# Head pairs of an attention layer laid over four row groups and arranged four banks at a time, with a new order of work

### What is the reference?

```python
xn = _layernorm(x, axis=-1)                       # x: (1, 2048, 128)
qkv = xn @ Wqkv + bqkv                            # H, D = 16, 8
q, k, v = split of qkv into (B, S, H, D)
scores = jnp.einsum('bthd,bshd->bhts', q, k * softmax_scale)
attention = jax.nn.softmax(scores + causal_mask, axis=-1)
context = jnp.einsum('bhts,bshd->bthd', attention, v)
x = x + (context @ Wout + bout) + ffn0(xn)        # ffn0: 128 -> 512 -> 128, ternary weights
x = x + linear_attn1(xn1) + ffn1(xn1)             # layer 1: attentions and 8 experts, split over the cores
```

### Which lines change?

Columns of the projection weights are permuted so that head pair `a` lies in row group `a % 4`. Arrangements become either four pairs in four row groups and four banks at once, or two pairs and two banks. Only the first two pairs of the first queries and keys are arranged in the front; all others become events of the plan, the pairs that the first job reads ahead of the rest. ScalarE does all copies home in the place of ScalarE and VectorE. The work on the bounds of the ternary weights goes from the plan's side work to the front. The values' products go to the end of the side work. The plan's model multiplies TensorE's durations by 1.7 until the first scores. The late query chunks are staged by four transfers in the place of two.

```diff
+def stage_spread_parts(sp, rows_of, parts_dram, chunk, staged):
+    spread = parts_dram.rearrange("(l h b d) r t -> h b (d r) l t", h=2, b=2, d=D)
+    for side in range(2):
+        for half in range(2):
+            home = rows_of(half, slice(64 * half, 64 * half + SCORE_ROWS), chunk)
+            sp.dma_start(home[:, 4 * side:4 * side + 4], spread[side, half]).then_inc(staged, 16)
...
     def take(act, e):
+        home = ks[:, 0:2, columns_of(TOKENS[0])] if e else qs[:, TOKENS[0], 0:2, :]
         act.wait_ge(arranged, 2 * e + 2)
-        act.copy(home_of(e), ps[:, 4:6, :]).then_inc(taken_by_act, 1)
+        act.copy(home, ps[:, 4 + 2 * e:6 + 2 * e, :]).then_inc(taken, 1)
...
-    def arrange(pe, e, bank, through=None):
-        home, pair = divmod(e, len(PAIRS))
-        key = ARRANGED[home]
+    def arrange(pe, key, pairs, bank, through=None):
...
         for r in range(3):
-            for m, a in enumerate(PAIRS[pair]):
-                these = slice(32 * (a // 2), 32 * (a // 2) + 32)
+            for m, a in enumerate(pairs):
+                these = slice(32 * (a % 4), 32 * (a % 4) + 32)
                 if r == 0 and through:
                     through(m)
-                ins = pe.matmul(ps[:, bank(m), :], tables[these, y, r, a % 2, :], source[these, r, :], start=(r == 0), stop=(r == 2),
+                ins = pe.matmul(ps[:, bank(m), :], tables[these, y, r, a // 4, :], source[these, r, :], start=(r == 0), stop=(r == 2),
                                 skip_group_check=True)
...
         subtract_middle(dve, 1)
-        take(1)
         subtract_high(dve, 2)
-        take(3)
+        bounds_of_weights(dve)
         subtract_middle(dve, 2)
-        take(5)
-        take(7)
...
         arrangement(0)
+        transposes(3)
         arrangement(1)
-        transposes(3)
-        for e in range(2, 2 * len(PAIRS)):
-            arrangement(e)
...
-    ONES = 3000
+    ONES, COLD = 3000, 1.7
...
+    def cold(self):
+        return 1 if self.scored or not self.slow else Clock.COLD
...
-ARRANGED = ((0, 3), (1, 3), (1, 2), (1, 1), "gap", (1, 0))
-PAIRS = ((0, 2), (4, 6), (1, 3), (5, 7))
-M1_SEEN = 16
+FIRST_PAIRS, SECOND_PAIRS, OTHER_PAIRS = (0, 1), (2, 3), (4, 5, 6, 7)
+ARRANGED = (((1, 2), FIRST_PAIRS), ((0, 3), OTHER_PAIRS), ((1, 1), FIRST_PAIRS), ((0, 3), SECOND_PAIRS), ((1, 3), OTHER_PAIRS),
+            ("gap", FIRST_PAIRS), ((1, 3), SECOND_PAIRS), ((1, 0), FIRST_PAIRS), ((1, 2), OTHER_PAIRS), ((1, 2), SECOND_PAIRS),
+            ((1, 1), OTHER_PAIRS), ((1, 1), SECOND_PAIRS), ("gap", OTHER_PAIRS), ("gap", SECOND_PAIRS), ((1, 0), OTHER_PAIRS),
+            ((1, 0), SECOND_PAIRS))
+M1_SEEN = 15
...
-         ("low", 4, 0, 0, 690, (9,)), ("gap_low", 0, 0, 0, 690, (10,)), ("bounds", 0, 0, 0, 2000, ()),
-         ("m1", 0, 400, 0, 280, ()), ("value", 0, 860, 0, 690, ()), ("value", 1, 860, 0, 690, ()), ("flat", 5, 900, 630, 0, ()), ("value", 2, 860, 0, 690, ()),
-         ("value", 3, 860, 0, 690, ()), ("flat", 6, 900, 630, 0, ()), ("flat", 7, 900, 630, 0, ()),
-         ("clear", 0, 0, 0, 500, (21,)))
+         ("low", 4, 0, 0, 690, (9,)), ("gap_low", 0, 0, 0, 690, (10,)), ("m1", 0, 400, 0, 280, ()),
+         ("flat", 5, 900, 630, 0, ()), ("flat", 6, 900, 630, 0, ()), ("flat", 7, 900, 630, 0, ()),
+         ("value", 0, 860, 0, 690, ()), ("value", 1, 860, 0, 690, ()), ("value", 2, 860, 0, 690, ()), ("value", 3, 860, 0, 690, ()),
+         ("clear", 0, 0, 0, 500, ()))
...
+    def staged(key, n):
+        if plan.homes and (key[0] != "q" or key[1] == ORDER[0]):
+            if n:
+                return exped, plan.at["arrange", last_keys, len(HOMES[-1][1]) - 1] + 1
+            steps = [e for e, (home, pairs) in enumerate(plan.homes) if home == key and pairs[0] == 0]
+            return (exped, plan.at["arrange", steps[0], 1] + 1) if steps else None
         return {"q": q_staged, "k": k_staged}[key[0]][key[1]]
```

More of the change, by code:

```diff
@@ L141, in layer0_front @@
         core.sem(f"gap_{n}") for n in ("made", "high", "rested", "middle", "split"))
-    arranged, taken_by_act, taken_by_dve, late_chain, late_split = (
-        core.sem(f"p0_{n}") for n in ("arranged", "taken_by_act", "taken_by_dve", "late_chain", "late_split"))
+    arranged, taken, late_chain, late_split = (
+        core.sem(f"p0_{n}") for n in ("arranged", "taken", "late_chain", "late_split"))
     stored = [core.sem(f"p0_stored{m}") for m in range(U - LATE)]
@@ L184, in scalar @@
         take(act, 0)
+        columns(act, 3)
         parts_of(act, 2)
-        take(act, 2)
-        columns(act, 3)
-        take(act, 4)
+        take(act, 1)
         middle_of(act, 2)
-        take(act, 6)
     def flat_of(act, u):
@@ L284, in late_transfers @@
         sp.wait_ge(stored[m], STORED)
-        stage_parts(sp, rows_of[0], q_parts_dram[:, :, columns_of(n)], n, q_staged[n])
+        stage_spread_parts(sp, rows_of[0], q_parts_dram[:, :, columns_of(n)], n, q_staged[n])
     def late_splits(pool, m):
@@ L351, in normalise @@
                                   ALU.subtract, ALU.mult).then_inc(tok_ready, 1)
-        def take(e):
-            dve.wait_ge(arranged, 2 * e + 2)
-            dve.tensor_copy(home_of(e), ps[:, 6:8, :]).then_inc(taken_by_dve, 1)
         statistics(0)
@@ L423, in all_moved @@
         dve.wait_ge(moved, U)
+        dve.wait_ge(v_moved, NC)
+        dve.wait_ge(m1_moved, 1)
     def projection(pe, u):
@@ L449, in side @@
                 "gap_middle": {"scalar": gap_middle_part}, "gap_low": {"vector": gap_low_part},
-                "bounds": {"vector": bounds_of_weights},
                 "value": {"tensor": lambda pe: value_products(pe, u), "vector": lambda dve: value_move(dve, u)},
@@ L470, in arrangement @@
         def arrangement(e):
[L471 to L474, removed]
+            for ins in arrange(pe, (e, TOKENS[0]), (0, 1), lambda m: 4 + 2 * e + m):
                 ins.then_inc(arranged, 1)
@@ L493, in tensor @@
         pe.wait_ge(high, FRONT)
-        pe.wait_ge(taken_by_act, len(PAIRS))
-        pe.wait_ge(taken_by_dve, len(PAIRS))
+        pe.wait_ge(taken, 2)
     programs = {"sync": sync, "scalar": scalar, "gpsimd": gpsimd, "vector": vector, "tensor": tensor}
@@ L528 @@
                  "special", "ready", "moved", "exped", "clear", "turned", "squared", "turns", "used", "before", "event", "entry", "lifts", "raised",
-                 "arranged", "homes", "sides", "aside")
+                 "arranged", "homes", "sides", "aside", "slow")
     def copy(self):
@@ L539, in copy @@
         other.lifts, other.raised = self.lifts, self.raised
-        other.arranged, other.homes, other.sides, other.aside = self.arranged, self.homes, self.sides, self.aside
+        other.arranged, other.homes, other.sides, other.aside, other.slow = self.arranged, self.homes, self.sides, self.aside, self.slow
         return other
+    def cold(self):
+        return 1 if self.scored or not self.slow else Clock.COLD
     def idle(self):
@@ L559, in rows @@
         begin = max(at, self.half[half])
-        end = begin + columns * Clock.COLUMN + Clock.NARROW
+        end = begin + columns * Clock.COLUMN * self.cold() + Clock.NARROW
         self.half = (end, self.half[1]) if half == 0 else (self.half[0], end)
@@ L565, in whole @@
     def whole(self, mode, at, duration):
-        end = self.begin(mode, at) + duration
+        end = self.begin(mode, at) + duration * self.cold()
         self.issue, self.half = end, (end, end)
@@ L624, in first_state, with home @@
         state.lifts, state.raised = (0,) * LIFTS, 0
-        state.arranged, state.homes, state.sides, state.aside = 0, (), (), 0
+        state.arranged, state.homes, state.sides, state.aside, state.slow = 0, (), (), 0, bool(self.homes)
         return state
-    def home(self, state, key):
-        if key not in self.homes:
+    def home(self, state, n, key):
+        if key[0] == "q" and key[1] != ORDER[0]:
             return self.arrives[key]
-        place = self.homes.index(key)
-        return state.homes[place] if place < len(state.homes) else NEVER
+        if n:
+            return state.homes[-1] if len(state.homes) == len(self.homes) else NEVER
+        for place, (home, pairs) in enumerate(self.homes):
+            if home == key and pairs[0] == 0:
+                return state.homes[place] if place < len(state.homes) else NEVER
+        return self.arrives[key]
     def operands(self, state, n, unit):
-        return max(self.home(state, ("q", self.jobs[n][0])), self.home(state, ("k", unit[2])), self.home(state, "gap") if unit[6] else 0)
+        if not self.homes:
+            return max(self.arrives["q", self.jobs[n][0]], self.arrives["k", unit[2]])
+        return max(self.home(state, n, ("q", self.jobs[n][0])), self.home(state, n, ("k", unit[2])), self.home(state, n, "gap") if unit[6] else 0)
     def keys_there(self, state):
@@ L665, in choices @@
                 at.append((max(in_rows, state.banks[0], self.operands(state, n, unit)), "lift"))
```

(60 more changed lines are left out.)

### What does the profiler show before the change?

One profiled execution on the slowest core, in us unless ns is written; L12 is line 12 of the kernel. 1 busy time (PEld: TensorE's weight loads), 2 busy tenths in 40 slices (PEclk: granted clock), 3 DMA queues, 4 the chain that ended last, 5 costly groups with the idle time before them and its releaser, 6 DMA issues. The chain is left out here.

```text
span 654.6 us, 13476 instructions; the slowest of 8 cores (644.1 to 654.6 us)
## 1 busy us (share of the span) xinstructions
PE 590.8 (90%) x5122; PEld 272.7 (42%) x5122; DVE 489.3 (75%) x1067; ACT 443.3 (68%) x1006; POOL 130.8 (20%) x179
## 2 busy tenths in 40 slices
PE   4799989999999999999999999967886688989598
PEld 2222342324432334334333445533754135565497
DVE  5676779998998988988989877783485778751444
ACT  3565669898999999989899888844135036646242
POOL 4008723101003010110122112355343000000000
PEclk9655699999999999999999999978888558996699
DMA  6000038300000000000003000000349503140000
GB/s 155 2 1 1 8 89 187 50 2 2 2 1 2 2 3 2 2 2 2 3 1 131 2 3 3 2 2 1 68 123 234 115 6 98 38 140 21 0 2 9
DMA packets 27609, 24.69 MB, mean 38 GB/s; under 512 B 6772, under 2 KB 25860, under 8 KB 27284
## 3 DMA queue, kind: packets, MB, share of 16 engines
q1 hardware_dynamic: 23352, 16.48, 10.7%
q10 hardware_dynamic: 4192, 7.34, 3.5%
HBM read 17.64 MB, written 6.03 MB: 36 GB/s over the span
## 5 line engine op out<-in xcount | busy, mean ns | idle before, releaser
L1298 ACT ACTIVATE a_probs<-psum 128x512 f32<-128x512 f32 (+8 forms) x768 | 331.4, 535 | 85.3 <-PE psum L1232 54.8
L1396 DVE TENSOR_REDUCE a_part_max<-psum 128x1 f32<-128x512 f32 (+4 forms) x504 | 325.1, 701 | 52.1 <-PE psum L1175 33.7
L1165 PE MATMUL psum<-ks,queries 48*128 48x512 bf16 (+3 forms) x676 | 177.4, 378 | 16.0 <-issue 7.4
L1226 PE MATMUL psum<-queries,ks 50*128 50x512 bf16 (+15 forms) x896 | 178.5, 321 | 4.9 <-DMA queries<-a_max_rows 3.8
L1248 PE MATMUL psum<-a_probs,values 128*9 128x512 f32 (+15 forms) x1792 | 171.6, 471 | 9.2 <-POOL a_probs L1348 7.0
L1165 PEld LDWEIGHTS psum<-ks,queries 48*128 48x128 bf16 x676 | 48.4, 95 | 138.5 <-DVE a_part_max L1396 94.9
L1226 PEld LDWEIGHTS psum<-queries,ks 50*128 50x128 bf16 x896 | 59.1, 95 | 90.8 <-ACT a_probs L1298 64.9
L1348 POOL TENSOR_SCALAR_AFFINE_SELECT a_probs<-a_probs 128x512 f32<-128x512 f32 x64 | 40.8, 638 | 164.3 <-ACT a_probs L1298 164.1
L1248 PEld LDWEIGHTS psum<-a_probs,values 128*9 128x9 f32 x1792 | 29.7, 89 | 51.1 <-issue 32.8
L1175 PE MATMUL psum<-future,rows 64*128 64x128 bf16 (+2 forms) x384 | 46.1, 222 | 0.0
L1393 DVE CUSTOM_DVE_ANT_0 xn<-psum,xn 128x512 f32<-128x512 f32 x60 | 38.9, 688 | 6.3 <-PE psum L1165 5.3
(11 more groups left out here) (224 smaller groups left out, 621.0 us busy)
## 6 DMA issues: line engine op xcount, KB each, us to landing
ks<-parts SPq DMA_DIRECT2D x8, 384.0 KB, 6.7
queries<-first_q_parts SPq DMA_DIRECT2D x6, 384.0 KB, 5.8
queries<-in_tables ACTq DMA_DIRECT2D x1, 2048.0 KB, 8.2
parts<-parts SPq DMA_DIRECT2D x4, 384.0 KB, 4.4
gates<-in_wg ACTq DMA_DIRECT2D x1, 1536.0 KB, 7.4
ups<-in_wu ACTq DMA_DIRECT2D x1, 1536.0 KB, 7.9
first_q_parts<-p_spare SPq DMA_DIRECT2D x3, 384.0 KB, 6.4
parts<-parts SPq DMA_DIRECT2D x4, 256.0 KB, 4.5
```

The lines of the kernel that those rows point to most:

```text
L1165: ins = pe.matmul(ps[:, bank + b, m * w:(m + 1) * w], qs[rows(half, False), cq, 2 * j + pr, i * P:(i + 1) * P], ks[rows(half, False), 2 * ...
L1226: ins = pe.matmul(bank[:, m, skip:W], ks[rows(half, True), 2 * j + pr, t * P:(t + 1) * P], qs[rows(half, True), cq, 2 * j + pr, skip:W], s ...
L1298: act.activation(probs[:, k % RING, half, prs[0]:prs[-1] + 1, skip:W], ps[:, bank_of(b), :].rearrange("p (h q) -> p h q", h=HB)[:, :, skip:W],
L1396: dve.tensor_reduce(part_max[live, b, :, kc].rearrange("p (h m i) -> p h m i", h=2, m=2)[:, halves[0]:halves[-1] + 1, prs[0]:prs[-1] + 1, ...
```

### What were the times without the change?

| | us |
|---|---|
| median of 3 runs | 657.43 (655.79 to 658.2) |
| profiled execution | 656.36 |
| its span, slowest core | 654.6 (the cores: 644.1 to 654.6) |

### Faster or slower?

The edit cost 1.3% of the run time.

The changed kernel took 662.81 us (median of 5 runs) where the kernel before, run beside it, took 655.79; the ratio is 1.0134 with a 95% interval of 1.0078 to 1.019. It is slower by 1.3%, where faster was forecast. (The ratio is formed from the comparison's runs pair by pair, not from the two medians, whose quotient is 1.011; one of the five runs, 708.87 us with one die at a clearly lower granted clock, is left out of it.)

The account below looks back on a forecast made before the run. The prediction took TensorE, at a low clock, to set the pace in the first hundred microseconds: 657.4 - 7.3 (arranging steps) - 2 (idle time filled) + 3 (waiting at four-bank arrangements) = 651.1 us, range 643 to 659.

Parts of the forecast that it names:

- the main term: Arranging on TensorE in the first hundred microseconds: 54 steps in place of 72, 7.3 us saved at the low clock.
- Four row groups run side by side, so 18 of 72 steps go, 7.3 us.: Arranging on TensorE: if four row groups overlap as two do, 72 steps become 54, saving 7.3 us at the low clock.
- The price of 0.405 us: Time taken for one arranging step on TensorE before the change: 25.5 us busy over 63 steps.
- An earlier first job fills 2 us of TensorE's idle time from 20 to 30 us.: First job can start after two arrangements instead of eight, filling 2 of TensorE's 3.1 us idle from 20 to 30 us.
- Four-bank arrangements give back 3 us by emptying the ring.: Each of six four-bank arrangements empties the whole ring of banks; TensorE waits 0.5 us each for ScalarE's copies, 3 us.
- the ring: The banks that arrangements fill and ScalarE copies out one after the other, at 599 ns each.
- What is saved early reaches the end.: TensorE has hardly any slack up to 400 us, so early savings should reach the kernel's end; no separate size.
- The stretches of low clock can swallow the gain.: Cores differ by 10.5 us with the clock, so a change in low-clock stretches can double or swallow the gain.
- only moved: The values' 4.1 us of products on TensorE were taken to move behind the scores, with no term in the sum.
- The strongest way to the other side, 662 us.: Four matmuls don't overlap, each four-bank arrangement waits some 1.5 us, low clock lasts longer: 662 us; slower overall had 0.13.
- the cost side of the sum: What the forecast gave back against its savings: only 3 us of TensorE's waiting at six four-bank arrangements.

### Why was the prediction wrong?

The forecast was 651 us, between 643 and 659, with the arranging in four row groups as the main term. The kernel took 662.81 us, 1.34% over the kernel before (interval 0.78 to 1.90%).

**The main cause is two hand-overs that the forecast did not look at, each worth about 6 us of the kernel's time.**

*The rows of ones.* The scores subtract the row maxima through two extra rows of their contraction, and two transfers write ones into these rows of the keys. They must come after the last arrangement of keys. The new order puts that arrangement right ahead of the first scores. The transfers, two packets of 32 KB each, land 6.4 to 9.2 us after their issue, depending on the core, where the plan assumes 3, and the row maxima land just behind them. On the slowest core TensorE stands still for 7.0 us (5.5 in the median of the cores, none before), and its granted clock goes from 0.96 (81 to 82 us) to 0.50 (82 to 88 us) and stays at 0.50 to 0.55 up to 96 us, at work again from 88.3 on. Shown from both sides: with the ones of three of the four key chunks sent earlier and the rest small, the changed kernel went from 1.34% to 0.45% over before (657.99 us); with the ones alone made late, the kernel before became 1.12% slower (661.24 us).

*GpSimd beside VectorE.* The bounds of the ternary weights are now taken in the front, so GpSimd starts on the weights at about 26 us and not at 50. VectorE cuts queries, keys and the gap into bf16 parts by subtractions of two operands in SBUF. Of the seven that now fall beside GpSimd's work, four take 1.61 to 1.75 us on the slowest core and the others 0.68 to 0.90, where each takes 0.69 alone. TensorE's arrangements wait for them: its idle time from 30 to 50 us is 4.3 us in the median of the cores, against 1.7 before. VectorE's maxima, which read PSUM, take 0.68 us for 512 columns with GpSimd busy or not. Holding GpSimd back until the last split brought the splits to 0.68 us and the changed kernel from 1.34% to 0.29% over before (657.04 us); moving the bounds back did the same (657.46 us, 0.36%). The rule behind it is in the Trainium skill (SBUF — State Buffer, "SBUF: two separate sides"): VectorE with two SBUF inputs and a GpSimd operation that reads SBUF take one port pair in turn, each for a whole instruction. The trace agrees: a GpSimd operation ran from 33.82 to 35.41 us, and the subtraction that VectorE began at 34.21 ended at 35.96, after 1.75 us. This cause was taken out of the changed kernel in two ways; it was not put into the kernel before.

With both undone the kernel took 654.72 us, ratio 0.9975 (0.9943 to 1.0007): the loss of 1.34% is gone, and no gain is shown in its place. One by one the two gave back 0.9 and 1.0 points, together 1.6; the intervals are too wide to say whether they add up in full.

Point by point:

- *Four row groups run side by side, so 18 of 72 steps go, 7.3 us.* The mechanism held: twelve matmuls, three steps of four banks, took 0.82 us at the upper clock and 1.57 us at the lower. The size was off. Arranging fell from 25.0 to 20.7 us (medians of cores), 4.3 us. The count was the miss: the kernel before did not always go two by two. Where two of its arrangements followed each other they ran four side by side (twelve matmuls in 0.84 us on core 7 at 39.36 us), so it had 66.5 steps and not 72, the changed kernel has 56.5, and 10 steps went, not 18. The price of 0.405 us was near: 4.3 us for 10 steps.
- *An earlier first job fills 2 us of TensorE's idle time from 20 to 30 us.* 0.9 us on the slowest cores (6.89 us busy before, 7.77 after), 1.2 in the median of the cores.
- *Four-bank arrangements give back 3 us by emptying the ring.* Too dear: the longest wait for ScalarE's copies home inside the attention was 1.3 us, once. It was the only cost in the sum; the waits for the rows of ones and for VectorE's subtractions were put at nothing, without a reason. A wait of 1.9 us for the first keys' copy stands ahead of the fourth projection, which was not foreseen.
- *What is saved early reaches the end.* Right, and it cut the other way: from the first to the last product with the values the two kernels take 355.6 and 355.8 us, so the 6.9 us lost ahead of it came through whole.
- *The stretches of low clock can swallow the gain.* Right in kind. With both causes undone the kernel still has 46.1 us of low clock between 20 and 110 us, where it had 39.2 before the change. The first scores come 5.8 us earlier and the first product no earlier: between them the clock is low for 9.7 us, before for none, and the values' matmuls that the new order puts there are 32 in the place of 8. The forecast took these as only moved.
- *The strongest way to the other side, 662 us.* Its time was met, with wrong reasons: four banks did overlap, and the ring cost little; only the longer low clock was so.

The step that failed was the cost side of the sum: it counted what the order removes and fills on TensorE and gave back only 3 us for the ring, and did not ask what each event had been placed ahead of. Two transfers and GpSimd's work had run in slack that the new order took away: 5.5 us of standstill and 2.6 us more idle time from 30 to 50 us (medians of cores), about 6 us of the kernel's time each. The saving beside it was sized at 7.3 us and measured 4.3.

What stays open: why the low clock lasts longer in the new order even without the standstill. With both causes undone, putting half of the values' products ahead of the scores again made no difference to the time (654.73 us, 0.9984). Sending all of the ones late but in small packets was not tried.

### What carries over to other kernels?

When an order is compressed, list the transfers that are issued behind the last event that moves, and measure their landing time in the trace before trusting the constant in the planner: 3 us were assumed, where the kernel before already needed 5.8 to 6.7 and the new order up to 9.2. Before counting steps saved, look in the trace whether the old order really takes them one after the other. Side work for GpSimd is not free because GpSimd is idle: in this kernel it cost nothing that shows beside VectorE's maxima from PSUM, and about 6 us beside its subtractions of two SBUF operands on the way to TensorE.

### What did the runs show of the hardware that was not expected?

- A packet of 32,768 bytes from HBM to one partition took 1.6 to 2.7 us in the kernel before and 1.6 to 3.8 us in the changed one; packets of 3,072 bytes mostly took 0.12 to 0.25 us. Row maxima issued 0.7 us behind the ones landed 6.1 to 8.9 us after issue in the place of 2.6.
- A gap of 4.4 us put into the kernel before, by the late ones alone, took its time up by 1.1%, about 7 us; 5.5 us of them show by the first product.
- Four matmuls of 32 rows and 512 columns in four row groups overlap: at the lower clock twelve took 1.57 us and six in two row groups 1.46; at the upper clock twelve took 0.82. Separate arrangements issued one behind the other overlap in the same way (0.84 us).
- Without any standstill the granted clock was low from 76.0 to 89.7 us on the slowest core of the changed kernel with the ones early, with TensorE busy 8.45 us of ten from 70 to 80 and all of the next ten.
